# A transformer block on eight cores: attention scores from fp32 to three fp32r passes

## The chip, the cores and the metric

The kernel runs on all 8 cores of one Trainium2 chip, with the same program on each. 16 sequences of 512 tokens are split over the cores, so each core computes two batches and no core needs another's data. The metric is the time of one execution on the chip, in microseconds (us), set by the slowest core.

The engines of a core are TensorE (PE in the profile, PEld for its weight loads), VectorE (DVE), ScalarE (ACT), GpSimd (POOL) and SyncE (SP). Each runs its own instructions in program order and waits on semaphores for the others.

## The reference, cut to what matters

```python
x = x + 0.5 * ffn(layernorm(x), Wr, Wi, Wo)          # 8 experts, top 2, no nonlinearity between Wi and Wo
x = x + attention(layernorm(x), W_qkv, W_o)
x = x + 0.5 * ffn(layernorm(x), Wr, Wi, Wo)

def attention(x, W_qkv, W_o):                         # x: (16, 512, 128), 16 heads of 64
    Q, K, V = einsum('bsm,qhdm->bqhsd', x, W_qkv)     # rotary on the first 32 of the 64 columns of Q and K
    scores = where(causal, -inf, Q @ K.T) / sqrt(64)
    return (softmax(scores) @ V) joined over heads, times W_o.T
```

All data are fp32. For each core there are 2 batches x 16 heads of 512 x 512 causal scores.

## The kernel before

Heads are taken two at a time. A pair lies on the 128 partitions, the first head on rows 0 to 63, the second on rows 64 to 127, so both heads' score matmuls use different halves of the array. A core works through 16 pairs: eight of its first batch, then eight of its second. In the text they are numbered 0 to 15 in that order; in the code `p` runs from 0 to 7 within a batch.

For each pair there are three units of scores, which follow the causal triangle (`UNITS = [[3], [2, 0], [1]]`): unit 0 is the last block of 128 queries against 512 keys, unit 1 is a block against 384 keys and one against 128, unit 2 a block against 256. Each unit of each head has a PSUM bank, five banks in turn.

The way of a pair through the engines:

- `project` (lines 474 to 478) computes Q and K of the pair two ahead, each as three passes in fp32r of high and low parts: `W_hi xT_hi`, `W_lo xT_hi`, `W_hi xT_lo`. VectorE's `rotate` (1056, 1057) multiplies by the cosine table and shuffles for the sine; GpSimd's `sum_rotated` (1264, 1270) multiplies by the sine table and adds. The result lies in `rot`, in three buffers taken in turn, and `qk_sum` tells of it.
- `scores` (498) multiplies rotated queries with rotated keys in fp32, one matmul for each head and block.
- VectorE's `maxima` (1097) adds the causal mask, moves the scores to `probs` and finds the row maxima.
- ScalarE's `exps` (752) takes the exponential and its sum.
- `turn_probs` (512) transposes the probabilities on TensorE, ScalarE's `copy_pt` (764) brings them to `probsT`, which also frees the unit's bank, and `weigh_values` (532) multiplies with V.
- `invert`, `spread_den`, `copy_r` and `normalise` divide by the sums; `out_project` (565) multiplies by `W_o`.

The order of the work is written out by hand: the function `body` of each engine runs over the pairs and calls these steps in a fixed order. On TensorE a pair is: scores of unit 0, transposes of unit 2 of the pair before, Q projection, scores of unit 1, K projection, values of the pair before, transposes of unit 0, scores of unit 2, transposes of unit 1. On VectorE it is: maxima 0, rotation of Q, maxima 1, rotation of K, own work, maxima 2, normalise, invert. On ScalarE: copies of unit 2 of the pair before, exponentials 0, 1, copies of unit 0, copies of unit 1, with exponentials 2 between.

Work of the two expert layers and the layer norms is put between these steps by two tables. `EXTRAS` places matmul units, as V (values), Y1 and Y2 (experts), T (transposes), L (router logits) and O (output projection). `VECTOR` places VectorE's own work: S (layer-norm statistics, line 893), A (`xn`, lines 912 and 918), G (ranking of the router logits, from line 940) and P (gates, 975 to 997). Its places 'b' to 'd' lie between the rotation of K and maxima 2. Work stands there in pair 2 (P, the gates of the second batch's first expert layer), pair 5 (S), pair 9 (A) and pair 13 (P); pair 5 has its `xn` behind maxima 2. GpSimd also adds up expert outputs (1284 to 1294), takes the reciprocal root of the variance (1255), and early on makes the low parts of the weights (`lower_weights`, 1335).

Of the kernel before, what the change touches and what calls it, by code (L numbers as in the profile page):

```python
# [12 lines left out]
P = 128  # L13
# [37 lines left out]


# [138 lines left out]
def build(nc, x, w_qkv, w_o, w_r, w_i, w_out, cos_q, sin_q, cos_k, sin_k, ident_d, rank_d, mask_d, out):  # L191
    outer = ExitStack()
    with outer:
# [23 lines left out]
        with ExitStack() as st:  # L217
            def asb(name, shape, dt=F32):
                return sb(name, shape, dt, st)

            def asem(name):
                return sem(name, st)
# [44 lines left out]
            zeros = asb("zeros", [P, S], F32R)  # L267

# [56 lines left out]
                asem(n) for n in ("pv_ready", "inv_done", "wide_done", "o_done"))  # L325
            O_BANK = 7
# [45 lines left out]
            with nc.Block() as block:  # L372

                @block.tensor
                def _(pe):
# [105 lines left out]
                    def scores(b, p, u):  # L481


                        pair, r = pair_no(b, 0, p), pair_no(b, 0, p) % 3
                        if u == 0:

                            pe.wait_ge(qk_sum, 2 * pair + 2)
                        taken_before = unit_no(pair, u, 1) - len(UNIT_BANKS)
                        if taken_before >= 0:

                            pe.wait_ge(pt_copied, taken_before + 1)
                        if pair == 0 and u == 2:

                            pe.wait_ge(shared_read_dve, shared.read["dve"]("K", 0, 0, 1))
                        for i in UNITS[u]:
                            at, n, q = SCORE_AT[i], (i + 1) * P, slice(i * P, (i + 1) * P)
                            for a in range(2):
                                mm = pe.matmul(unit_bank(pair, u, a)[:, at:at + n], rot[OWN[a], r, 0, q], rot[OWN[a], r, 2, 0:n],  # L498
                                               start=(i == UNITS[u][0]), stop=(i == UNITS[u][-1]), skip_group_check=True)
                                if i == UNITS[u][-1]:  # L500
                                    mm.then_inc(scores_ready, 1)
# [177 lines left out]
                def _(act):  # L679
# [75 lines left out]

                    def copy_pt(b, sh, p, u, heads=(0, 1)):
# [58 lines left out]
                    def body(b, first, last):  # L815
                        for p in range(NPAIR):
# [7 lines left out]
                            exps(b, p, 0)  # L824
                            run(extras(p, "mid", first, last), b, first)
# [30 lines left out]
                def _(dve):  # L856
# [201 lines left out]

                    def first_pair():
# [143 lines left out]
                    def body(b, first, last):  # L1203
                        for p in range(NPAIR):
# [12 lines left out]
                            if started and more:  # L1217
                                rotate(b, nsh, pn, 2)
                            own(b, p, "b", first, last)
# [260 lines left out]
```

## Time and profile before

| | |
|---|---|
| median of three runs | 256.62 us (255.94 to 256.71) |
| profiled execution | 256.27 us |
| its span, slowest core (the others from 252.7) | 254.5 us |
| TensorE busy | 236.0 us, 93% |
| VectorE busy | 186.4 us, 73% |
| ScalarE busy | 158.5 us, 62% |
| GpSimd busy | 125.2 us, 49% |
| granted clock of TensorE, mean of the cores | 0.987 to 0.993 of 2.4 GHz |

The span goes from the first to the last instruction of the core; the execution's time lies 1.8 us above it. A busy share is an average over stages, so it does not tell what sets the end. The chain of work that ended last does: it is followed back from the last instruction to what released each one. Idle time in a row of a timeline stands in brackets with the instruction that ended it.

### The profile page before, as it was taken

Reading aid. Unit: us, or ns where it says so; the run is one execution under the profiler, and the core shown is the slowest. Engines: PE = TensorE matmul, PEld = TensorE weight load, DVE = VectorE, ACT = ScalarE, POOL = GpSimd, SP = SyncE. Lnnn points to the kernel's source line nnn. Section 1 sums busy time; section 2 is a strip of 40 time slices with the busy share of each in tenths; the row PEclk is TensorE's granted clock in tenths of the full one; section 3 lists DMA queues with packets and bytes.
Section 4 is the critical chain, followed back from the end, with each engine's and each line's share of the span. In section 5 each row is a group of like instructions: output and inputs, shape, how many; then the busy total and the mean of one; then the engine's idle time right before and its main releaser. Section 6 shows DMA issues by size and latency. Waiting matters only on the chain.

```text
span 254.5 us, 4465 instructions; the slowest of 8 cores (252.7 to 254.5 us)
## 1 busy us (share of the span) xinstructions
PE 236.0 (93%) x1418; PEld 157.8 (62%) x1418; DVE 186.4 (73%) x629; ACT 158.5 (62%) x488; POOL 125.2 (49%) x124
## 2 busy tenths in 40 slices
PE   7899987799989999989999999999999999999980
PEld 6688755466555757555766675565758556667760
DVE  3497688776997886987766649778585995753596
ACT  2257238377748365677668676778766679682733
POOL 3035449594649767856280807263543340404854
PEclk9999999999999999999999999999999999999996
DMA  6990000000000000000000000000000000000011
GB/s 99 318 331 24 0 0 1 0 3 1 0 4 0 0 3 1 1 3 0 0 3 0 1 3 1 0 3 0 0 4 0 0 3 1 1 3 0 0 41 41
DMA packets 4326, 5.69 MB, mean 22 GB/s; under 512 B 592, under 2 KB 2896, under 8 KB 4176
## 3 DMA queue, kind: packets, MB, share of 16 engines
q1 hardware_dynamic: 3744, 5.22, 7.2%
q10 hardware_dynamic: 560, 0.20, 0.3%
q8 instruction: 11, 0.18, 0.3%
q14 instruction: 11, 0.09, 0.1%
HBM read 4.89 MB, written 0.52 MB: 21 GB/s over the span
## 4 chain that ended last, share of the span: by engine, by line
PE 78%; DVE 8%; ACT 6%; POOL 3%; DMA 2%; issue 2%; SPq 0%; DVEq 0%; POOLq 0%; ACTq 0%
PE banks L498 16%; PE banks L512 14%; PE banks L532 13%; PE banks L565 6%; PE banks L393 5%; PE banks L474 4%; PE banks L386 4%; PE banks L387 3%; PE banks L388 3%; ACT probs L752 3%; PE banks L478 3%; PE banks L475 3%; DMA probsT<-in_L_ffn_Wo_dram 2%; PE banks L545 2%; ACT probsT L764 2%
## 5 line engine op out<-in xcount | busy, mean ns | idle before, releaser
L752 ACT ACTIVATE probs<-probs,negmax 128x512 f32<-128x512 f32 (+3 forms) x128 | 70.6, 556 | 24.3 <-DVE negmax L1097 24.3
L1097 DVE CUSTOM_DVE_ANT_0 probs<-banks,causal 128x512 f32<-128x512 f32 (+3 forms) x128 | 56.0, 485 | 31.0 <-PE banks L498 30.8
L764 ACT ACTIVATE probsT<-banks 128x512 f32<-128x512 f32 (+3 forms) x128 | 48.6, 435 | 31.3 <-PE banks L512 31.0
L1264 POOL TENSOR_TENSOR rot<-rot,tables 128x512 f32<-128x512 f32 x30 | 38.8, 1293 | 59.4 <-DVE rot L1057 58.2
L512 PEld LDWEIGHTS banks<-ident,probs 128*128 128x128 f32 x320 | 34.9, 141 | 29.5 <-ACT probs L752 14.1
L498 PE MATMUL banks<-rot 64*128 64x512 f32 (+3 forms) x256 | 47.2, 468 | 1.7 <-ACT probsT L764 1.7
L512 PE MATMUL banks<-ident,probs 128*128 128x128 f32 x320 | 46.5, 280 | 0.0
L1270 POOL TENSOR_TENSOR rot<-rot 128x512 f32<-128x512 f32 x30 | 38.4, 1281 | 2.4
L532 PE MATMUL banks<-probsT,V 128*64 128x128 f32 (+3 forms) x256 | 38.2, 439 | 0.4 <-ACT probsT L764 0.4
L498 PEld LDWEIGHTS banks<-rot 64*128 64x128 f32 x256 | 20.8, 185 | 18.4 <-ACT probsT L764 8.7
L752 ACT ACTIVATION_READ_ACCUMULATOR probs<-probs,negmax 128x1 f32 x128 | 24.6, 192 | 0.0
L532 PEld LDWEIGHTS banks<-probsT,V 128*64 128x64 f32 x256 | 15.9, 136 | 13.7 <-issue 10.1
L393 PE MATMUL banks<-zeros 128*128 128x512 f32 x82 | 22.5, 420 | 1.3 <-POOL zeros L1340 1.3
L1284 POOL TENSOR_TENSOR Z<-Z 128x512 f32<-128x512 f32 x8 | 10.5, 1318 | 25.8 <-DVE Z L1013 25.6
L1057 DVE STREAM_SHUFFLE rot<-banks 128x512 f32<-128x512 f32 x30 | 22.1, 736 | 0.0
L1056 DVE TENSOR_TENSOR rot<-banks,tables 128x512 f32<-128x512 f32 x30 | 20.6, 686 | 0.5 <-PE banks L478 0.5
L393 PEld LDWEIGHTS banks<-zeros 128*128 128x128 f32 x82 | 16.2, 203 | 4.8 <-POOL zeros L1340 1.3
L474 PE MATMUL banks<-xT_hi,W_hi 128*128 128x512 f32 x32 | 15.2, 475 | 0.9 <-issue 0.9
L565 PE MATMUL banks<-WoT,OT 128*128 128x128 f32 x128 | 15.7, 276 | 0.0
L565 PEld LDWEIGHTS banks<-WoT,OT 128*128 128x128 f32 x128 | 15.1, 192 | 1.0 <-issue 0.8
L386 PE MATMUL banks<-M_hi,xT_hi 128*128 128x512 f32 x32 | 13.7, 428 | 0.4 <-DVE xT_lo L932 0.4
L1335 POOL TENSOR_TENSOR W_lo<-wn,W_hi 128x512 fp32r<-128x512 f32 x6 | 7.7, 1288 | 10.6 <-DVE gate L997 8.9
(103 smaller groups left out, 340.6 us busy)
## 6 DMA issues: line engine op xcount, KB each, us to landing
wn<-in_L_attn_W_qkv_dram SPq DMA_DIRECT2D x1, 1024.0 KB, 7.9
probsT<-in_L_ffn_Wi_dram SPq DMA_DIRECT2D x2, 256.0 KB, 5.1
probsT<-in_L_ffn_Wo_dram SPq DMA_DIRECT2D x2, 256.0 KB, 5.6
wn<-in_L_attn_W_qkv_dram SPq DMA_DIRECT2D x1, 512.0 KB, 10.4
WoT<-in_L_attn_W_o_dram SPq DMA_DIRECT2D x1, 512.0 KB, 11.0
tables<-in_cos_q_dram SPq DMA_DIRECT2D x1, 256.0 KB, 8.2
tables<-in_sin_q_dram SPq DMA_DIRECT2D x1, 256.0 KB, 8.6
tables<-in_cos_k_dram SPq DMA_DIRECT2D x1, 256.0 KB, 8.7
```

Source lines behind the costliest of these rows:

```text
L386: pe.matmul(o, l_hi, r_hi, start=True, stop=False)
L393: pe.matmul(o, zeros[:, 0:P], zeros[:, :], start=True, stop=True)
L474: pe.matmul(o, W_hi[:, w, cols], xT_hi[""][:, :], start=True, stop=False)
L498: mm = pe.matmul(unit_bank(pair, u, a)[:, at:at + n], rot[OWN[a], r, 0, q], rot[OWN[a], r, 2, 0:n], start=(i == UNITS[u][0]), stop=(i == U ...
L512: mm = pe.transpose(unit_bank(pair, u, a)[:, to:to + P], probs[:, a, at:at + P], ident[:, :])
L532: mm = pe.matmul(banks[a * DK:(a + 1) * DK, O_BANK, j * P:S], V[:, j, hd * DK:(hd + 1) * DK], probsT[:, a, j, j * P:S], start=(j == QT - 1 ...
L565: mm = pe.matmul(o[:, i * P:(i + 1) * P], OT[:, p, i * P:(i + 1) * P], WoT[:, p, :], start=(p == pairs[0] and (i == 0 or last and i == QT ...
L752: ex = act.activation(probs[:, a, cols], probs[:, a, cols], ACT.Exp, scale=-1.0, bias=negmax[:, a, i:i + 1], accum_out=den[:, p % 2, i, a: ...
L764: cp = act.activation(probsT[:, a, 0:i + 1, i * P:(i + 1) * P], of.rearrange("p (j c) -> p j c", c=P), ACT.Copy)
L1097: mx = dve.tensor_tensor_reduce(probs[:, a, cols], unit_bank(pair, u, a)[:, at:at + (i + 1) * P], causal[:, S - (i + 1) * P:S], -1.0, 3e38 ...
L1264: pool.tensor_tensor(rot[:, r, n + 1, :], rot[:, r, n + 1, :], tables[:, n + 1, :], ALU.mult).then_inc(sin_done, 1)
L1270: pool.tensor_tensor(rot[:, r, n, :], rot[:, r, n, :], rot[:, r, n + 1, :], ALU.add).then_inc(qk_sum, 1)
```

## The change

From pair 2 on (`WHOLE_PAIRS = 2`), the scores are no longer one fp32 matmul for each head and block, but three fp32r passes: high by high, high by low, low by high, each for both heads, all added up in the same bank. `scores_ready` is told by the last pass.

The high parts are made by ScalarE, one copy of Q and K together (128 x 1024) rounded to fp32r, in `high_qk`; it is called for the next pair, between the exponentials of unit 0 and the other work there. The low parts are made by VectorE, one subtraction of the same size, in `low_qk`, called for the next pair behind the rotation of K and ahead of the own work in place 'b'. Two buffers each, taken in turn. TensorE waits for `parts_low` in place of `qk_sum`; ScalarE waits for `qk_sum`, VectorE for `parts_high`. GpSimd's program is the same.

```diff
+WHOLE_PAIRS = 2
...
+            qk_hi = asb("qk_hi", [P, 2, 2, S], F32R)
+            qk_lo = asb("qk_lo", [P, 2, 2, S], F32R)
...
-                        if u == 0:
+                        if u == 0 and pair < WHOLE_PAIRS:
 
                             pe.wait_ge(qk_sum, 2 * pair + 2)
+                        elif u == 0:
+
+                            pe.wait_ge(parts_low, pair - WHOLE_PAIRS + 1)
...
-                            for a in range(2):
-                                mm = pe.matmul(unit_bank(pair, u, a)[:, at:at + n], rot[OWN[a], r, 0, q], rot[OWN[a], r, 2, 0:n],
-                                               start=(i == UNITS[u][0]), stop=(i == UNITS[u][-1]), skip_group_check=True)
-                                if i == UNITS[u][-1]:
-                                    mm.then_inc(scores_ready, 1)
+                            hi, lo = qk_hi[:, pair % 2], qk_lo[:, pair % 2]
+                            passes = [(hi, hi), (hi, lo), (lo, hi)] if pair >= WHOLE_PAIRS else [None]
+                            for n_, parts in enumerate(passes):
+                                for a in range(2):
+                                    if pair >= WHOLE_PAIRS:
+                                        left, right = parts[0][OWN[a], 0, q], parts[1][OWN[a], 1, 0:n]
+                                    else:
+                                        left, right = rot[OWN[a], r, 0, q], rot[OWN[a], r, 2, 0:n]
+                                    ends = i == UNITS[u][-1] and n_ == len(passes) - 1
+                                    mm = pe.matmul(unit_bank(pair, u, a)[:, at:at + n], left, right,
+                                                   start=(i == UNITS[u][0] and n_ == 0), stop=ends, skip_group_check=True)
+                                    if ends:
+                                        mm.then_inc(scores_ready, 1)
...
+                    def high_qk(b, sh, p):
+
+                        k, r = pair_no(b, sh, p), pair_no(b, sh, p) % 3
+
+                        act.wait_ge(qk_sum, 2 * k + 2)
+                        if k > WHOLE_PAIRS + 1:
+
+                            act.wait_ge(scores_ready, unit_no(k - 2, 2, 1) + 1)
+                        act.activation(qk_hi[:, k % 2, :, :], rot[:, r, 0:3:2, :], ACT.Copy).then_inc(parts_high, 1)
...
                             exps(b, p, 0)
+                            if started and not (last and nsh):
+                                high_qk(b, nsh, pn)
                             run(extras(p, "mid", first, last), b, first)
...
+                    def low_qk(b, sh, p):
+
+                        k, r = pair_no(b, sh, p), pair_no(b, sh, p) % 3
+
+                        dve.wait_ge(parts_high, k - WHOLE_PAIRS + 1)
+                        dve.tensor_tensor(qk_lo[:, k % 2, :, :], rot[:, r, 0:3:2, :], qk_hi[:, k % 2, :, :].bitcast(F32),
+                                          ALU.subtract).then_inc(parts_low, 1)
...
                                 rotate(b, nsh, pn, 2)
+                            sh1, p1 = after(p, 1)
+                            if started and not (last and sh1):
+                                low_qk(b, sh1, p1)
                             own(b, p, "b", first, last)
```

The program's order shows it in three places. On VectorE in pair 2, from the rotation of K to the maxima of unit 2 (written ISA); before:

```order
L1056 TENSOR_TENSOR rot<-banks,tables 128x512
L1057 STREAM_SHUFFLE rot<-banks 128x512
L975 TENSOR_REDUCE total<-expo 128x4
L978 TENSOR_TENSOR rank<-row,col 128x32
L981 RECIPROCAL inv_total<-total 128x4
L984 TENSOR_TENSOR taken<-rank,rank_table 128x32
L988 SCALAR_TENSOR_TENSOR inv_scaled<-inv_total,root 128x4
L992 TENSOR_TENSOR chosen<-expo,taken 128x32
L997 TENSOR_TENSOR gate<-chosen,inv_scaled 128x32
L1097 ISA probs,negmax<-banks,causal 128x256
```

And the same place now, with the line numbers of the changed kernel:

```order
L1085 TENSOR_TENSOR rot<-banks,tables 128x512
L1086 STREAM_SHUFFLE rot<-banks 128x512
L1093 TENSOR_TENSOR qk_lo<-rot,qk_hi 128x1024
L1004 TENSOR_REDUCE total<-expo 128x4
L1007 TENSOR_TENSOR rank<-row,col 128x32
L1010 RECIPROCAL inv_total<-total 128x4
L1013 TENSOR_TENSOR taken<-rank,rank_table 128x32
L1017 SCALAR_TENSOR_TENSOR inv_scaled<-inv_total,root 128x4
L1021 TENSOR_TENSOR chosen<-expo,taken 128x32
L1026 TENSOR_TENSOR gate<-chosen,inv_scaled 128x32
L1134 ISA probs,negmax<-banks,causal 128x256
```

The subtraction stands between the rotation and the gates, and the gates and the maxima follow it. On VectorE in pair 9, before:

```order
L1057 STREAM_SHUFFLE rot<-banks 128x512
L912 TENSOR_SCALAR xn<-X,meanvar 128x128 x4
L1097 ISA probs,negmax<-banks,causal 128x256
L1097 ISA negmax 128x1
L1097 ISA probs,negmax<-banks,causal 128x256
```

The same place now:

```order
L1086 STREAM_SHUFFLE rot<-banks 128x512
L1093 TENSOR_TENSOR qk_lo<-rot,qk_hi 128x1024
L941 TENSOR_SCALAR xn<-X,meanvar 128x128 x4
L1134 ISA probs,negmax<-banks,causal 128x256
L1134 ISA negmax 128x1
L1134 ISA probs,negmax<-banks,causal 128x256
```

Here it stands ahead of the four `xn`. On TensorE, unit 1 of a pair and what follows it (x2 is the two heads), before:

```order
L498 MATMUL banks<-rot 128x384 x2
L498 MATMUL banks<-rot 128x128 x2
L474 MATMUL banks<-xT_hi,W_hi 128x512
L475 MATMUL banks<-xT_hi,W_lo 128x512
L478 MATMUL banks<-xT_lo,W_hi 128x512
```

The same place from pair 2 on:

```order
L515 MATMUL banks<-qk_hi 128x384 x2
L515 MATMUL banks<-qk_lo,qk_hi 128x384 x2
L515 MATMUL banks<-qk_hi,qk_lo 128x384 x2
L515 MATMUL banks<-qk_hi 128x128 x2
L515 MATMUL banks<-qk_lo,qk_hi 128x128 x2
L515 MATMUL banks<-qk_hi,qk_lo 128x128 x2
L480 MATMUL banks<-xT_hi,W_hi 128x512
L481 MATMUL banks<-xT_hi,W_lo 128x512
L484 MATMUL banks<-xT_lo,W_hi 128x512
```

Each matmul has become three; what stands around them keeps its place.

## Rows read from the trace of the kernel before

**Rows 1.** The page, part 4: the chain that ended last, shares of the span.
```profile
PE 78%; DVE 8%; ACT 6%; POOL 3%; DMA 2%; issue 2%; SPq 0%; DVEq 0%; POOLq 0%; ACTq 0%
PE banks L498 16%; PE banks L512 14%; PE banks L532 13%; PE banks L565 6%; PE banks L393 5%; PE banks L474 4%; PE banks L386 4%; PE banks L387 3%; PE banks L388 3%; ACT probs L752 3%; PE banks L478 3%; PE banks L475 3%; DMA probsT<-in_L_ffn_Wo_dram 2%; PE banks L545 2%; ACT probsT L764 2%
```
**Rows 2.** The chain in time order, scores of pair 7: start us, us, what.
```profile
124.27 1.06 PE banks L498 x4
...
126.61 1.07 PE banks L498 x8
...
132.34 0.63 PE banks L498 x4
```
**Rows 3.** Timelines of GpSimd and VectorE, then the chain, pairs 1 to 3.
```profile
58.72 1.29 POOL L1335 TENSOR_TENSOR W_lo<-wn,W_hi 128x512 fp32r<-128x512 f32 x1
...
60.59 0.42 DVE L943 TENSOR_TENSOR ge<-logit 128x256 f32<-128x256 f32 x1
...
72.34 0.41 DVE L1097 CUSTOM_DVE_ANT_0 probs<-banks,causal 128x256 f32<-128x256 f32 x1
...
74.38 0.91 issue
```
**Rows 4.** Timeline of TensorE, end of pair 5: start us, us, ..., idle before and releaser.
```profile
111.75 1.01 PE L406 MATMUL banks<-ident,xn 128*128 128x128 f32 x4 [0.85 <-DVE xn L918]
```
**Rows 5.** Timeline of VectorE, pair 9.
```profile
157.37 1.96 DVE L912 TENSOR_SCALAR xn<-X,meanvar 128x128 f32<-128x128 f32 x4
```
**Rows 6.** Timeline of VectorE, pair 13, and the chain, pair 14.
```profile
206.34 0.41 DVE L1097 CUSTOM_DVE_ANT_0 probs<-banks,causal 128x256 f32<-128x256 f32 x1
...
209.82 3.49 ACT probs L752 x12
```
**Rows 7.** Timeline of TensorE, pairs 6 and 7.
```profile
119.30 1.09 PE L512 MATMUL banks<-ident,probs 128*128 128x128 f32 x8
120.22 0.60 PE L545 MATMUL banks<-ident,inv_wide 128*128 128x128 f32 x4
...
125.98 0.39 PE L475 MATMUL banks<-xT_hi,W_lo 128*128 128x512 f32 x1
126.21 0.40 PE L478 MATMUL banks<-xT_lo,W_hi 128*128 128x512 f32 x1
```
**Rows 8.** Groups of weight loads by form: count, busy us, mean ns, idle before.
```profile
L498 PEld LDWEIGHTS banks<-rot 64*128 64x128 f32 x256 | 20.8, 185 | 18.4 <-ACT probsT L764 8.7 <-issue 4.5 <-POOL rot L1270 0.4
...
L475 PEld LDWEIGHTS banks<-xT_hi,W_lo 128*128 128x128 f32 x32 | 6.1, 190 | 0.2
```
**Rows 9.** Timeline of ScalarE, pairs 1 and 7.
```profile
48.99 0.63 ACT L690 ACTIVATE xT_hi<-xT_full 128x512 fp32r<-128x512 f32 x1 [3.15 <-DVE xT_full L925]
...
126.98 0.72 ACT L752 ACTIVATE probs<-probs,negmax 128x512 f32<-128x512 f32 x1
...
128.69 0.62 ACT L752 ACTIVATE probs<-probs,negmax 128x384 f32<-128x384 f32 x1 [0.91 <-DVE negmax L1097]
...
131.50 1.09 ACT L764 ACTIVATE probsT<-banks 128x512 f32<-128x512 f32 x2 [0.73 <-PE banks L512]
```
**Rows 10.** Timelines of GpSimd and VectorE, pairs 1, 2 and 13.
```profile
48.66 1.28 POOL L1270 TENSOR_TENSOR rot<-rot 128x512 f32<-128x512 f32 x1
49.73 0.76 DVE L932 TENSOR_TENSOR xT_lo<-xT_full,xT_hi 128x512 fp32r<-128x512 f32 x1 [0.77 <-ACT xT_hi L690]
50.02 1.62 POOL L1264 TENSOR_TENSOR rot<-rot,tables 128x512 f32<-128x512 f32 x1
...
68.38 1.26 POOL L1264 TENSOR_TENSOR rot<-rot,tables 128x512 f32<-128x512 f32 x1
68.40 1.30 DVE L984 TENSOR_TENSOR taken<-rank,rank_table 128x32 f32<-128x32 f32 x1
...
203.69 0.19 DVE L984 TENSOR_TENSOR taken<-rank,rank_table 128x32 f32<-128x32 f32 x1
```
**Rows 11.** Timeline of VectorE, pair 7.
```profile
133.00 0.42 DVE L1097 CUSTOM_DVE_ANT_0 probs<-banks,causal 128x256 f32<-128x256 f32 x1 [2.39 <-PE banks L498]
```

More of the change, by code:

```diff
@@ L325, in build @@
                 asem(n) for n in ("pv_ready", "inv_done", "wide_done", "o_done"))
+            parts_high, parts_low = asem("parts_high"), asem("parts_low")
             O_BANK = 7
```

## The prediction

> **What bounds the kernel now.** I read the page's chain of work first, then the same chain in order of time, then the timelines of single engines in three kinds of pairs. A core works through 16 pairs of heads; I number them 0 to 15 in order of execution.
>
> The chain gives TensorE 78% of the span, and its largest line is the scores, 16% [rows 1]. In time order one sees why: in pairs 6 to 8 the chain hardly leaves TensorE, and a pair's scores stand on it as three pieces, one per unit: 1.06, 1.07 and 0.63 us [rows 2]. In such a pair each microsecond off TensorE comes off the end.
>
> Four stretches are different. In pair 2 VectorE computes its gates behind the key rotation and reaches the maxima of the last unit without any idle time before them; after that the chain shows 0.91 us in which TensorE only waits to issue [rows 3]. In pair 5 TensorE waits 0.85 us for VectorE's `xn` [rows 4]. In pair 9 VectorE's four `xn`, 1.96 us, stand between the key rotation and the maxima of the last unit [rows 5]. In pairs 13 and 14 VectorE comes late to the last maxima of 13, and twelve exponential records of 14, 3.49 us, are one link [rows 6]. There TensorE time is not what counts; time on VectorE or ScalarE is.
>
> **What the score matmuls save.** The 512-column and the 256-column unit differ by 1.06 - 0.63 = 0.43 us in the chain, 1.68 ns a column for both heads, and 0.20 us is left as fixed cost. The mixed unit agrees: 0.20 + 512 x 1.68 ns = 1.06 against 1.07 [rows 2].
>
> One fp32r pass of 512 columns takes 0.23 us from start to start (125.98 to 126.21), 0.45 ns a column. A short matmul with its own load of 128 columns takes (120.22 - 119.30) / 8 = 0.115 us [rows 7]; I take that as the least. So, with heads side by side as now and the fixed 0.20 kept:
> - unit 0: 0.20 + 3 x 0.23 = 0.89, saves 0.17;
> - unit 1: 0.20 + 3 x (384 x 0.45 ns + 0.115) = 1.06, saves 0.01, since the three passes of 128 columns are bound by their loads;
> - unit 2: 0.20 + 3 x 0.115 = 0.55, saves 0.08.
>
> Together 0.26 us a pair. No row shows fp32r on half the rows of the array, so two bounds: 0.18 if each pass is 5% slower than these rows, and 1280 x (1.68 - 3 x 0.42) ns = 0.54 if a pass is a quarter of today's column time and loads vanish. I take 0.26, from the nearest rows. A loss needs heads that do not overlap, a rival below.
>
> Here a rule speaks for more. The Trainium skill ("TensorE: Matmul & The Clock Gate", section on the weight-path perf modes) has a load of 128 weights that are not FP32 made fast automatically. If high and low parts counted so, an estimate with 0.45 ns for every column saves 0.44 a pair, and the sum below would be 1.3 lower. In this trace the load of an fp32r part takes 190 ns, that of the fp32 scores 185 [rows 8]: no fast load shows, and I keep 0.26.
>
> Seven pairs are bound by TensorE throughout (4, 6, 7, 8, 11, 12, 15): 7 x 0.26 = 1.8. In pairs 3, 10, 14 and 15 a few tenths more follow from units that start behind another engine; I give them 0.4 in all. Pairs 2, 5, 9 and 13 hang on VectorE and get nothing. Gain 2.2 us.
>
> **What ScalarE's high copy costs.** 14 copies of 1024 elements, each between the exponentials of units 0 and 1. A 512-element copy to fp32r took 0.63 us; an exponential goes from 0.62 at 384 to 0.72 at 512, 0.10 per 128, so 1024 elements come to 0.63 + 0.40 = 1.03, some 0.95 in a queue whose instructions overlap by 0.1. The copy stands where ScalarE idles 0.91 us for the maxima, and the tenth that is left goes into the next gap, 0.73 before the copy of transposed probabilities [rows 9]. Without that cover it would cost 0.95 a pair. Its wait for the rotated sums is met, since GpSimd makes them one pair earlier. In pair 14 VectorE has no rotation to do, the exponentials stand back to back on the chain [rows 6], and all 0.95 counts.
>
> **What VectorE's low part costs.** 14 subtractions of 1024 elements behind the key rotation. The 512-element form, `xT_lo`, took 0.76 us from 49.73, but GpSimd's sum beside it ran until 49.94, which leaves 0.55; two of them make 1.1 [rows 10]. In pair 7 VectorE idles 2.39 us between the key rotation and the maxima of unit 2 [rows 11]. The subtraction hides there, even with a wait of one GpSimd instruction (1.26): 1.1 + 1.26 = 2.36. Held longer, it would cost every pair.
>
> That wait is real. A 32-element `taken` on VectorE took 1.30 us when it started beside a GpSimd product that took 1.26; in pair 13 it took 0.19. The other way, a GpSimd product took 1.62 instead of 1.26 when it started with VectorE's `xT_lo`, started earlier, still open. All of these read two tensors from SBUF, as the new subtraction does [rows 10]. The Trainium skill ("SBUF — State Buffer", "Who interferes with whom") calls it an exclusive lock for a whole instruction. By that alone each of the four subtractions below costs its 1.1 and at most the rest of one GpSimd instruction, 0.2 in pair 2, and the losses would be 4 x 1.3 + 0.95 = 6.15. The rows let me also follow GpSimd's queue, which the subtraction pushes into the operations behind it:
>
> - Pair 2: the subtraction waits 0.2 for GpSimd's running sum and runs 1.1, and GpSimd's three next instructions start 1.0 later. The gates collide with these three as today, so they end 1.1 later. Besides, the low part in pair 1 pushes GpSimd's `W_lo` from 58.72 to about 59.7, ending 61.0, and VectorE's `ge` of 60.59 waits 0.4 for it [rows 3]; from there to pair 3 VectorE hardly pauses. Loss 1.1 + 0.3 = 1.4.
> - Pair 5: the layer-norm statistics stand behind the subtraction, so they, the reciprocal root on GpSimd and the four `xn` come 1.1 later. The scores that start the pair are 0.17 shorter. Loss 0.9.
> - Pair 9: the four `xn` took 1.96, of which one GpSimd instruction is a wait [rows 5]. With the subtraction ahead, GpSimd's next product is due when it ends, and the sum after that meets the third `xn`: between 1.1 (one collision, as today) and 1.1 + 1.26 - 0.2 = 2.2. I take 1.9, since the order of both queues makes it two.
> - Pair 13: as in pair 2, with two GpSimd instructions instead of three, and the small operations after them: 1.0 to 1.4, I take 1.2. Pair 14 starts its maxima that much later.
> - Pair 14, on ScalarE: 0.95.
>
> Loss 1.4 + 0.9 + 1.9 + 1.2 + 0.95 = 6.35 (4.3 to 7.6).
>
> **Sum.** 6.35 - 2.2 = +4.15 on the profiled execution's 256.27 us: 260.4 us. The median of the three timed runs is 256.62, 0.35 above; I stay with the profiled sum and give the 0.35 to the upper end.
>
> **Rivals.**
> - *Faster: the collisions fall apart.* Seven VectorE operations of pairs 2, 5, 9 and 13 show 1.0 to 1.3 us today (three, one, one, two), as `taken` does [rows 10]: some 7 x 1.1 = 8 us of waiting for GpSimd. The subtraction shifts GpSimd's queue against them, and each collision that no longer happens returns 1.1. From four on the change is a gain; with six, 256.27 + 4.15 - 6.6 = 253.8. Against it: GpSimd's instructions stand close behind each other after the rotation, and the operations only move along with them.
> - *No change:* three vanish, or loads vanish (0.54 a pair makes the gain 4.2) and losses are at their low end: 256.3 to 257.1.
> - *Slower by more: the subtraction loses the port to the whole rotation.* If GpSimd's next instruction always goes first, low waits for up to three of them, 3 x 1.26 + 1.1 = 4.9 against 2.39 of idle time [rows 11]; with the first half done, some 1.5 too late in nine ordinary pairs: 260.4 + 13 = 273. Against it the row of 1.62, where the VectorE instruction that had waited went ahead of GpSimd's next [rows 10].
> - *The change doesn't do what it says:* fp32r passes of two heads do not overlap. Six passes in sequence make a pair 3 x 2 x (0.23 + 0.17 + 0.115 + 0.115) + 0.60 = 4.4 instead of 2.76: 14 x 1.6 = 22 beside the losses, about 284. Nothing in the rows asks for it.
>
> **How the numbers follow.** Forecast 0.76; collisions fall apart 0.10; no change 0.08; port lost every time 0.04; no overlap 0.02. Runs of this kernel cannot tell less than about 0.3% from no change, 0.8 us: 255.85 to 257.4. Faster 0.10; same 0.09, with a hundredth of the forecast's low end; slower 0.81. With its terms at their bounds the forecast runs from 256.27 + 4.3 - 4.2 = 256.4 to 256.27 + 7.6 - 1.7 + 0.35 = 262.5. As they won't all lie at one end, I give 257.3 to 262.5, which leaves out the first and the last two rivals and nearly all of no change, with a little of the forecast's own: about 2 in 10, rounded.
>
> **What would show it.** Right: score pieces in the chain of about 0.9, 1.05 and 0.55 us; in ordinary pairs ScalarE's idle time before the exponentials of unit 1 and VectorE's before the maxima of unit 2 nearly gone, with TensorE still the chain; and the starts of pairs 3, 6, 10 and 15 later, counted from those of pairs 2, 5, 9 and 13, by 1 to 2 us each, with VectorE's subtraction and GpSimd's sums ahead of what TensorE waits for. Wrong: score pieces no shorter than now (nothing to set against the losses); waits in ordinary pairs too; or those four stretches no longer than now, in which case my reading of the port failed.

## The result and the profile after

| | before | after |
|---|---|---|
| median of four runs | 256.36 us | 267.51 us |
| range of the runs | 255.94 to 256.71 | 266.85 to 268.3 |
| profiled execution, and its span | 256.27, 254.5 us | 268.3, 266.5 us |

After over before is 1.0437 (95% interval 1.0414 to 1.046): 11.2 us slower, where the prediction had 4.15 and a range that ended at 262.5. The direction was right and the size was not.

The page of the changed kernel, slowest core (core 2). The line `PEclk` is TensorE's granted clock in 40 slices of 6.7 us, in tenths of full speed, the next line shown the shares of the chain; the last two are groups of instructions with busy time and mean ns of one:

```profile
span 266.5 us, 4729 instructions; the slowest of 8 cores (260.1 to 266.5 us)
...
PE 242.6 (91%) x1530; PEld 172.1 (65%) x1530; DVE 207.5 (78%) x643; ACT 172.8 (65%) x502; POOL 136.6 (51%) x124
...
PEclk9999999999968999968999999799999986999997
...
PE 68%; DVE 16%; POOL 6%; ACT 6%; issue 3%; DVEq 0%; POOLq 0%; ACTq 0%
...
L1304 POOL TENSOR_TENSOR rot<-rot,tables 128x512 f32<-128x512 f32 x30 | 49.1, 1636 | 57.3 <-DVE rot L1086 56.1
...
L1093 DVE TENSOR_TENSOR qk_lo<-rot,qk_hi 128x1024 fp32r<-128x1024 f32 x14 | 19.6, 1402 | 0.2 <-ACT qk_hi L781 0.2
```

The same line of the clock in the page before, on its slowest core:

```profile
PEclk9999999999999999999999999999999999999996
```

Two things stand out. VectorE's share of the chain has gone up from 8 to 16% and GpSimd's from 3 to 6%, ScalarE's is 6% as before, and TensorE's is down from 78% [rows 1], as losses on VectorE would make it. And the clock has four dips that were not there. In them the record says 0.50, that is 1.2 instead of 2.4 GHz. The next rows give busy time by engine and the granted clock (the column behind POOL) of the same 6 us, on core 2 and on core 7:

```profile
core 2: us, PE busy (x) PEld busy (x) DVE busy (x) ACT busy (x) POOL busy (x), PEclk, DMA share, GB/s
75.00:81.00 6.00, 5.35 (x20) 3.62 (x20) 5.54 (x18) 3.98 (x10) 3.77 (x5) 0.50 0.00 0
```

```profile
75.00:81.00 6.00, 5.10 (x36) 3.01 (x36) 5.97 (x20) 4.49 (x14) 3.85 (x5) 1.00 0.00 0
```

Core 2 gets 20 matmuls done where core 7 does 36, with nearly the same busy time. A busy share doesn't show a halved clock; the count of instructions does.

To see what each part cost, I took the start of each pair's first score matmul from TensorE's timelines and subtracted. Core 7 was the profiled core before. In the changed kernel it has one stretch at half clock, in pair 14; core 2 has four. The last column is an experiment below in which TensorE multiplies zeros during its longer waits and no core has such a stretch between 55 and 240 us; its zeros ahead of pairs 3 and 14 count for the pair before, so these pairs stand together.

| pairs, us | before, core 7 | after, core 7 | after, core 2 | waits filled, core 2 |
|---|---|---|---|---|
| 4, 7, 8, 11, 12 together | 63.0 | 61.5 | 61.5 | 61.5 |
| 2 and 3 | 26.1 | 27.0 | 29.6 | 27.1 |
| 5 | 11.6 | 13.0 | 13.1 | 13.0 |
| 6 | 11.5 | 11.2 | 13.6 | 11.2 |
| 9 | 12.5 | 14.3 | 14.3 | 14.3 |
| 10 | 10.2 | 10.1 | 11.4 | 10.1 |
| 13 and 14 | 21.7 | 25.5 | 25.7 | 23.9 |
| 15 to the end | 36.5 | 36.2 | 36.2 | 36.3 |

Without the half clock the change adds 4.3 us (last column against the first), close to the 4.15 that was forecast. That holds against core 7, on which the forecast was worked out and whose pairs 2 and 3 took 26.1 us before; the other seven cores took 24.8 there, and from pair 2 on they lose 5.3 to 5.6 us. The half clock adds 2.6 + 2.4 + 1.3 + 1.8 = 8.1 on core 2 in pairs 2 and 3, 6, 10, and 13 and 14, by the unrounded starts, which makes it the slowest.

The falls follow waits of TensorE. Its timeline on core 2 and then on core 7 in pair 3: start, us, instruction, idle time before it and who ended it.

```profile
74.50 1.18 PE L529 MATMUL banks<-ident,probs 128*128 128x128 f32 x4 [1.66 <-ACT probs L769]
76.34 0.77 PE L480 MATMUL banks<-xT_hi,W_hi 128*128 128x512 f32 x1 [0.65 <-issue]
```

```profile
74.42 0.93 PE L529 MATMUL banks<-ident,probs 128*128 128x128 f32 x4 [1.38 <-ACT probs L769]
76.25 0.47 PE L480 MATMUL banks<-xT_hi,W_hi 128*128 128x512 f32 x1 [0.90 <-issue]
```

Both cores wait 2.3 us in two pieces. The first matmul of the Q projection then takes 0.77 us on core 2 and 0.47 on core 7. So the wait alone doesn't decide: the same wait is followed by a fall of the clock on one core and not on another. In this execution a fall followed in 22 places of 32 (5 cores in pair 3, 6 in pair 6, 4 in pair 10, 7 in pair 14). The Trainium skill ("TensorE: Matmul & The Clock Gate", Part 1, on the HAM clock gate) says that what the monitor behind this clock looks at runs free and isn't reset when a kernel starts. Cores that differ agree with that, but no run here moves a wait against the monitor to show it.

### The profile page after: what moved, and what is told of

Read it like the earlier page. It is cut to its first block, busy times and chain, and to the rows that moved or that the text cites. A ratio compares the mean times of both kernels' runs of the same rounds, so it can differ in the third digit from the quotient of the medians.

```text
span 266.5 us, 4729 instructions; the slowest of 8 cores (260.1 to 266.5 us)
## 1 busy us (share of the span) xinstructions
PE 242.6 (91%) x1530; PEld 172.1 (65%) x1530; DVE 207.5 (78%) x643; ACT 172.8 (65%) x502; POOL 136.6 (51%) x124
## 4 chain that ended last, share of the span: by engine, by line
PE 68%; DVE 16%; POOL 6%; ACT 6%; issue 3%; DVEq 0%; POOLq 0%; ACTq 0%
PE banks L515 12%; PE banks L549 11%; PE banks L529 11%; PE banks L399 7%; PE banks L582 5%; PE banks L480 3%; PE banks L392 3%; DVE probs L1134 3%; ACT probs L769 3%; PE banks L393 2%; PE banks L394 2%; PE banks L484 2%; PE banks L481 2%; DVE rot L1086 2%; ACT probsT L791 2%
## 5 line engine op out<-in xcount | busy, mean ns | idle before, releaser
L1304 POOL TENSOR_TENSOR rot<-rot,tables 128x512 f32<-128x512 f32 x30 | 49.1, 1636 | 57.3 <-DVE rot L1086 56.1
L529 PEld LDWEIGHTS banks<-ident,probs 128*128 128x128 f32 x320 | 35.7, 143 | 27.0 <-ACT probs L769 14.1
L529 PE MATMUL banks<-ident,probs 128*128 128x128 f32 x320 | 48.1, 286 | 3.1 <-ACT probs L769 3.0
L549 PE MATMUL banks<-probsT,V 128*64 128x128 f32 (+3 forms) x256 | 40.5, 460 | 0.4 <-ACT probsT L791 0.4
L549 PEld LDWEIGHTS banks<-probsT,V 128*64 128x64 f32 x256 | 16.7, 143 | 14.7 <-issue 11.2
L515 PE MATMUL banks<-qk_hi 64*128 64x512 f32 (+3 forms) x112 | 23.1, 408 | 1.4 <-ACT probsT L791 1.4
L1093 DVE TENSOR_TENSOR qk_lo<-rot,qk_hi 128x1024 fp32r<-128x1024 f32 x14 | 19.6, 1402 | 0.2 <-ACT qk_hi L781 0.2
L515 PEld LDWEIGHTS banks<-qk_hi 64*128 64x128 f32 x112 | 11.4, 200 | 12.9 <-ACT probsT L791 6.8
L515 PE MATMUL banks<-qk_lo,qk_hi 64*128 64x512 f32 (+3 forms) x112 | 19.5, 343 | 0.0
L515 PE MATMUL banks<-qk_hi,qk_lo 64*128 64x512 f32 (+3 forms) x112 | 19.4, 342 | 0.0
L480 PE MATMUL banks<-xT_hi,W_hi 128*128 128x512 f32 x32 | 16.4, 511 | 0.7 <-issue 0.7
```

The lines of the kernel that those rows point to most:

```text
L480: pe.matmul(o, W_hi[:, w, cols], xT_hi[""][:, :], start=True, stop=False)
L515: mm = pe.matmul(unit_bank(pair, u, a)[:, at:at + n], left, right, start=(i == UNITS[u][0] and n_ == 0), stop=ends, skip_group_check=True)
L529: mm = pe.transpose(unit_bank(pair, u, a)[:, to:to + P], probs[:, a, at:at + P], ident[:, :])
L549: mm = pe.matmul(banks[a * DK:(a + 1) * DK, O_BANK, j * P:S], V[:, j, hd * DK:(hd + 1) * DK], probsT[:, a, j, j * P:S], start=(j == QT - 1 ...
L1304: pool.tensor_tensor(rot[:, r, n + 1, :], rot[:, r, n + 1, :], tables[:, n + 1, :], ALU.mult).then_inc(sin_done, 1)
```

## The experiments

Theory A: the losses are those of the forecast, and the waits that they make on TensorE draw its clock down, which the sum left out. Theory B: the three passes themselves draw the clock down, wherever they stand. In the last column a "fall" is one core's stretch at half clock between 55 and 240 us of the profiled execution. The ratios are to runs of the kernel before that were taken beside each kernel, with medians of 256.2 to 256.59 us.

| kernel | median us | over before (95%) | falls |
|---|---|---|---|
| before | 256.36 | | 0 |
| changed kernel | 267.51 | 1.0437 (1.0414 to 1.046) | 22 |
| e1_low_late | 266.3 | 1.0425 (1.0339 to 1.0511) | 21 |
| e2_parts_unused | 265.92 | 1.0374 (1.033 to 1.0417) | 8 |
| e3_parts_once | 257.4 | 1.0034 (1.0014 to 1.0054) | 5 |
| e4_fill | 267.23 | 1.0414 (1.0376 to 1.0452) | 16 |
| e5_fill_early | 261.12 | 1.017 (1.0126 to 1.0213) | 0 |
| e6_select | 255.65 | 0.9969 (0.9945 to 0.9994) | 4 |
| e7_shuffle | 260.39 | 1.0138 (1.0091 to 1.0185) | 10 |
| e8_pool_low | 259.84 | 1.0137 (1.0079 to 1.0196) | 5 |
| e9_select_fill | 254.9 | 0.9937 (0.9914 to 0.9959) | 0 |
| e10_select_five | 255.05 | 0.9941 (0.9925 to 0.9958) | 0 |

**The parts without the passes.** The high and low parts are made and waited for, but the scores stay fp32:

```diff
-                            passes = [(hi, hi), (hi, lo), (lo, hi)] if pair >= WHOLE_PAIRS else [None]
+                            passes = [None]
```

> High and low parts are made as in the changed kernel and waited for, but the scores are computed in fp32 from the rotated queries and keys as before. Theory A (parts cost, passes gain): the gain of about 0.3 us a pair is gone and the losses stay, 269 to 271 us, with the same long TensorE waits and stretches at half clock. Theory B (the passes draw the clock down): the clock stays at 0.99 and the time is 256.4 plus the waits alone, 6 us, so about 262.

Between the two. The cores without a fall show the parts' price alone: pairs 3, 5, 9 and 14 grew by 2.3, 1.2, 1.9 and 2.3 us against the seven cores that agreed before (the first is 1.1 against core 7). Eight falls came with no pass in the kernel, so B can't be the whole cause. They are fewer than 22, but TensorE's waits are shorter here too, as fp32 scores take longer: 1.8 us in pair 3 for 2.3, and 2.1 at the end of pair 5 for 2.5. Whether the passes add to the falls behind a given wait is not shown. The clock on its page:

```profile
PEclk9999999999979999988999999799999999999996
```

**The passes without the parts.** Parts are made for pairs 2 and 3 only, and later scores no longer wait for any (the same condition stands at `low_qk`, and TensorE waits for `qk_sum` again from pair 4 on):

```diff
-                            if started and not (last and nsh):
+                            if started and pair_no(b, nsh, pn) < 4:
                                 high_qk(b, nsh, pn)
...
```

> Parts are made for pairs 2 and 3 only; pairs 4 to 15 run their three passes on these stale parts (this leaves out their high and low parts, so the output differs). It shows the passes without the cost of parts. Theory A: ordinary pairs gain 0.3 us as in the changed kernel, those bound by VectorE little; pairs 1 and 2 still pay for their parts, 2 us in pairs 2 and 3 and perhaps one stretch at half clock there; 255 to 258 us, and from pair 4 on no stretch at half clock and 2 to 3 us less than before. Theory B (passes draw the clock down): half-clock stretches in pairs 5 to 14 too, over 262 us.

As A expected. From pair 4 on all eight cores run three passes with no fall, and most pairs are 0.3 us shorter than before (pair 14 is 0.3 longer). The only dip before the end is in pair 3, behind the subtraction that is left in pair 2:

```profile
PEclk9999999999985999999999999999999999999998
```

Were it the passes, they would have done it here in the twelve pairs from 4 on too. B, the passes by themselves, is out.

**Waits filled with matmuls of zeros.** First attempt: zeros into banks that are free anyway, ahead of the transposes of probabilities in pairs 3 and 14 and ahead of the transposes of `xn` (T) at the end of pairs 5 and 9:

```diff
+FILL_PROBS = {3: 7, 14: 6}
+FILL_QUERY = {3: 3}
+FILL_TURN = {("T", 0, 1): (6, 0, 10), ("T2", 1, -1): (10, 0, 9)}
...
```

> The changed kernel, with TensorE multiplying zeros into a free score bank where it waits: 7 and 3 matmuls in pair 3, 10 before the transposes at the end of pair 5, 9 at the end of pair 9, 6 in pair 14. All waits on VectorE and ScalarE stay. Theory A (what goes beyond the forecast, 267.5 against 260.4, is the clock that falls behind these waits): no stretch at half clock after the first 40 us and before the end, 260 to 262.5 us. Rival C (the waits are longer than forecast and the clock matters little, since TensorE only catches up with VectorE): 265 us or more, with full clock.

Half a miss. Pairs 6 and 10 took 11.2 and 10.1 us in all eight cores, with no fall. The other two fills wait for a bank that only ScalarE's copy frees, and so begin too late (core 7, pair 3):

```profile
75.70 3.35 PE L402 MATMUL banks<-zeros 128*128 128x512 f32 x7 [2.39 <-ACT probsT L808]
```

That is my misplacement, and the clock fell there on all eight cores. The time is where C had put it, but not with a full clock, so this run doesn't decide between A and C. Second attempt, with these two fills ahead of the scores of pairs 3 and 14, into a bank that is free by then:

```diff
-FILL_PROBS = {3: 7, 14: 6}
+FILL_SCORES = {3: 6, 14: 6}
```

> As the first filled kernel, but in pairs 3 and 14 the six matmuls on zeros stand ahead of the scores of unit 0, in the bank that these scores need anyway, so that they wait for nothing that the scores don't wait for; 3 more ahead of the Q projection of pair 3, 10 and 9 at the end of pairs 5 and 9 as before. All waits on VectorE and ScalarE stay. Theory A (beyond the waits it is the clock): no or few stretches at half clock, pair 3 takes 16 us, pair 14 13.8 us in all cores, total 260 to 262. Rival C (the clock matters little): 265 us or more.

As A expected. TensorE's timeline on core 2, in pairs 3 and 5:

```profile
71.89 1.55 PE L402 MATMUL banks<-zeros 128*128 128x512 f32 x6
...
75.37 0.97 PE L402 MATMUL banks<-zeros 128*128 128x512 f32 x3
76.17 0.48 PE L483 MATMUL banks<-xT_hi,W_hi 128*128 128x512 f32 x1
...
110.81 2.54 PE L402 MATMUL banks<-zeros 128*128 128x512 f32 x10
113.60 1.01 PE L415 MATMUL banks<-ident,xn 128*128 128x128 f32 x4 [0.24 <-DVE xn L964]
```

The clock on its page, without a dip until the last slice:

```profile
PEclk9999999999999999999999999999999999999995
```

The Q projection of pair 3 starts at 76.17, against 76.34 on core 2 and 76.25 on core 7 of the changed kernel: the zeros bring nothing forward, and the waits are as long as ever. They only keep TensorE at work. All eight spans are 257.9 to 258.5 us, where they were 260.1 to 266.5. Pair by pair the cores take what a core of the changed kernel takes where it has no fall (pairs 13 and 14, for one, 23.9 us as on core 0), so the 267.51 - 261.12 = 6.4 us between the two kernels are the clock, and what is left is the forecast's 260.4 within 0.3%.

**The subtraction later.** `low_qk` behind `normalise`, out of the way of what VectorE does ahead of the maxima:

```diff
-                            if started and not (last and sh1):
-                                low_qk(b, sh1, p1)
                             own(b, p, "b", first, last)
...
                             normalise(b, p)
+                            if started and not (last and sh1):
+                                low_qk(b, sh1, p1)
```

> VectorE's subtraction stands behind the maxima of unit 2 and the normalisation, no longer ahead of the gates, the statistics and xn; all else as in the changed kernel. Theory A (the loss comes from the subtraction standing ahead of VectorE's own work in pairs 2, 5, 9 and 13, and TensorE's clock then falls behind the longer waits): pairs 5 and 9 lose nothing, pairs 2 and 13 still lose about 1 us each since VectorE has no idle time behind its normalisation there either, pair 14 still its copy on ScalarE; the total is 257 to 260 us against 267.5. Theory B (the three passes themselves draw the clock down, wherever the subtraction stands): above 264 us, with stretches at half clock in every core as in the changed kernel.

A miss, and the time is where B had put it, which the passes without the parts have ruled out above. The subtraction now stands straight before the scores that need it, and TensorE waits for it there (core 3, start of pair 3):

```profile
75.87 0.50 PE L515 MATMUL banks<-qk_hi 64*128 64x512 f32 x2 [1.69 <-DVE qk_lo L1093]
```

Pair 3 fell back to 13.4 us on seven cores, but pairs 2, 5, 6 and 13 grew by 1.6, 2.0, 1.2 and 2.3 (pair 6 with a fall on every core). Pair 9 lost nothing, as expected. The loss moved, and 21 falls remained.

**The same place without the second tensor.** VectorE fills the place of the low part with two shuffles, each of which reads one tensor:

```diff
-                        dve.tensor_tensor(qk_lo[:, k % 2, :, :], rot[:, r, 0:3:2, :], qk_hi[:, k % 2, :, :].bitcast(F32),
-                                          ALU.subtract).then_inc(parts_low, 1)
+                        same = list(range(32))
+                        dve.stream_shuffle(qk_lo[:, k % 2, 0, :], rot[:, r, 0, :], mask=same)
+                        dve.stream_shuffle(qk_lo[:, k % 2, 1, :], rot[:, r, 2, :], mask=same).then_inc(parts_low, 1)
```

> The subtraction of the low part is replaced by two shuffles of 512 elements from the same source (this leaves out the low parts: the passes use the high parts three times, so the output differs). A shuffle reads one tensor; two take 0.61 + 0.74 = 1.35 us against 1.1 for the subtraction alone. If the port shared with GpSimd is part of the loss, GpSimd's product behind the rotation returns from 1.64 to about 1.29 us on average and pair 9 costs 1.3 us instead of 1.8; pairs 3 and 14 stay within 0.5. If the port plays no part, GpSimd's products stay at 1.64 and every pair costs 0.2 more. Total 264 to 268 either way, since the clock falls behind the waits.

Faster than expected. Groups of its page:

```profile
L1305 POOL TENSOR_TENSOR rot<-rot,tables 128x512 f32<-128x512 f32 x30 | 38.9, 1296 | 62.5 <-DVE rot L1086 61.4
...
L1095 DVE STREAM_SHUFFLE qk_lo<-rot 128x512 f32<-128x512 f32 x14 | 10.7, 765 | 0.0
L1094 DVE STREAM_SHUFFLE qk_lo<-rot 128x512 f32<-128x512 f32 x14 | 10.6, 755 | 0.0
```

The two shuffles take 1.52 us together, longer than the 1.40 of the subtraction, and still the one core without a fall, core 7, ends at 255.3 us, 3.0 earlier than in the filled kernel. GpSimd's product is back from 1.64 to 1.30 us. Pairs 2, 3, 5, 9, 13 and 14 lose 1.0 + 1.4 + 1.8 + 2.2 = 6.4 us when the waits are filled. Nearly half of that thus goes with the second tensor: I take it as what the subtraction does to GpSimd, and GpSimd to the operations behind it. The ten falls, six of them in pair 6, are in the 260.39 still. The Trainium skill ("SBUF — State Buffer", "Who interferes with whom") says that a VectorE instruction with at most one SBUF input, outside its 2-port modes, doesn't contend with GpSimd. The trace agrees: GpSimd's product is at 1.30 us with the shuffles.

**The low part on GpSimd**, at the start of the pair before, and the high part on ScalarE at the end of the pair before that; passes in all but pairs 0, 1, 2 and 6:

```diff
-                        dve.tensor_tensor(qk_lo[:, k % 2, :, :], rot[:, r, 0:3:2, :], qk_hi[:, k % 2, :, :].bitcast(F32),
+                        pool.tensor_tensor(qk_lo[:, n % 2, :, :], rot[:, r, 0:3:2, :], qk_hi[:, n % 2, :, :].bitcast(F32),
...
```

> GpSimd makes the low parts, at the start of the pair before they are needed, and ScalarE the high parts at the end of the pair before that; pairs 0, 1, 2 and 6 stay fp32. VectorE does nothing for the parts. Theory A (the loss is VectorE's place in its bound pairs and the clock behind it): ordinary pairs 0.3 us shorter, pairs 3, 5, 9 and 14 lose at most some collisions with GpSimd's longer work, 0.5 each: 253 to 256 us. If the passes or the longer GpSimd work bring their own waits, over 257 us.

A miss. In place of VectorE, ScalarE is now late on these rows of core 7, as its high copy stands ahead of the copies that free the banks. A row of TensorE's timeline, pair 8:

```profile
137.88 0.44 PE L516 MATMUL banks<-qk_hi 64*128 64x384 f32 x2 [0.51 <-ACT probsT L795]
```

And two pieces of its chain (start, us, what), from pair 13 to 14:

```profile
209.69 0.94 ACT qk_hi L785
210.63 0.28 ACT probsT L795
```

**Passes only where TensorE is the bound.** The theory's use: three passes in pairs 4, 5, 7, 8, 9, 11, 12 and 13, so that no part is made in pairs 2, 5, 9, 13 and 14:

```diff
-WHOLE_PAIRS = 2
+PARTS = [4, 5, 7, 8, 9, 11, 12, 13]
...
```

> Three passes only in pairs 4, 5, 7, 8, 9, 11, 12 and 13, whose parts are made in pairs where VectorE and ScalarE have idle time; the others stay fp32 and no parts are made for them. Theory A: no pair is longer than before, five to eight pairs are 0.3 us shorter, no stretch at half clock: 254 to 255.2 us, faster than before. If making parts costs in ordinary pairs too (rival D): 256 us or more.

Nearly: faster than before, by less. Four cores had a fall in pair 6, behind a wait for T that had grown to 1.4 us on all eight: TensorE now came to it 0.3 us earlier, and the `xn` took 2.16 us instead of 1.77 beside GpSimd's sum, so they ended 0.2 later. Pair 5 is thus 0.2 us longer than before, and pair 14 is 0.4 longer. TensorE's timeline on core 2:

```profile
109.67 1.01 PE L412 MATMUL banks<-ident,xn 128*128 128x128 f32 x4 [1.40 <-DVE xn L951]
```

The window behind it, same core, columns as above:

```profile
111.00:114.30 3.30, 3.30 (x11) 1.57 (x7) 2.38 (x6) 1.44 (x4) 0.00 (x0) 0.50 0.00 0
```

Two ways to mend it. One adds a fill there, the other leaves pairs 4, 5 and 13 in fp32:

```diff
+FILL_TURN = {("T", 0, 1): (6, 0, 5)}
...
```

> As e6_select (three passes in pairs 4, 5, 7, 8, 9, 11, 12 and 13 alone), with five matmuls of zeros on TensorE ahead of the transposes at the end of pair 5, where that kernel waits 1.4 us for VectorE's xn and four of its eight cores showed the half clock in pair 6. If the clock is the cost there: pair 6 takes 11.5 us in all eight cores (13.0 to 13.1 in four without the fill), no stretch at half clock before 245 us, and the time falls by what the slowest core then no longer has: 254.6 to 255.4. If the fall has another cause, the four cores stay at 13.0 and the time at 255.65.

```diff
-PARTS = [4, 5, 7, 8, 9, 11, 12, 13]
+PARTS = [7, 8, 9, 11, 12]
```

> Three passes in pairs 7, 8, 9, 11 and 12 alone. Pair 5 keeps its fp32 scores, so TensorE comes to the transposes at the end of pair 5 no earlier than in the kernel before and waits 0.85 us there, not 1.4. If it is the wait that draws the clock down, there is no half clock in pair 6 in any core; pair 4 is 0.3 longer than in e6_select (13.6), pair 13 0.3 longer (10.4) and pair 14 0.4 shorter (11.2). Time 254.9 to 255.6. If the fall of the clock follows the passes themselves wherever they are, pairs 7 to 13 show it: 256 or more.

Both as expected, at 254.9 and 255.05 us, and both faster than either kernel of this case: 1.7 and 1.5 us below the 256.59 of the kernel before beside them. TensorE's timeline of the first, core 2:

```profile
107.30 1.41 PE L400 MATMUL banks<-zeros 128*128 128x512 f32 x5
108.95 1.01 PE L413 MATMUL banks<-ident,xn 128*128 128x128 f32 x4 [0.24 <-DVE xn L961]
```

And the same window:

```profile
111.00:114.30 3.30, 3.30 (x22) 2.10 (x22) 3.30 (x11) 2.88 (x7) 0.29 (x1) 1.00 0.00 0
```

In the same 3.3 us TensorE does 22 matmuls instead of 11. In the second the wait is 0.85 us as before [rows 4], and pair 6 takes 11.5 us in all eight cores. The falls tell these two from the kernel with four; the times alone do not, as the intervals of the ratios overlap.

## Why the prediction was wrong

**What the passes save: right.** The score pieces in the chain of the changed kernel, a pair at full clock, with 0.89, 1.06 and 0.55 forecast, against 1.06, 1.07 and 0.63 before [rows 2]:

```profile
130.85 0.89 PE banks L515 x6
...
133.04 1.01 PE banks L515 x12
...
138.71 0.55 PE banks L515 x6
```

Heads overlap and loads did not vanish. The five pairs bound by TensorE gave 1.5 us where 1.3 was forecast, pairs 6 and 15 another 0.6 for 0.5. (The forecast's lower bound of 0.18 us a pair comes to 0.17 by its own rows; nothing hangs on it.)

**What the parts cost: right in sum on core 7, partly by luck, with one term too small.** Pairs 13 and 14 lost 2.2 us, where 1.2 + 0.95 was said. Pairs 2 and 3 lost 1.0 net on core 7, for 1.4 less what the passes save there, but 2.3 on the seven other cores, where VectorE had one wait for GpSimd fewer before (last section): measured from the pair's start, the maxima that end pair 2 came 1.1 us later than on core 7 before, and 1.4 later on core 2 by the same measure, while `ge` in pair 1 was held by 0.1 (core 2) and not by 0.4. VectorE's timeline in pair 9, core 7 (start, us, instruction):

```profile
158.22 1.35 DVE L1093 TENSOR_TENSOR qk_lo<-rot,qk_hi 128x1024 fp32r<-128x1024 f32 x1
159.50 2.93 DVE L941 TENSOR_SCALAR xn<-X,meanvar 128x128 f32<-128x128 f32 x4
```

and GpSimd's:

```profile
158.57 2.15 POOL L1304 TENSOR_TENSOR rot<-rot,tables 128x512 f32<-128x512 f32 x1
```

The four `xn` take 2.93 for 1.96 [rows 5]: two collisions, not one, and the pair lost 1.8 of the 1.9 forecast. The product that was due as the subtraction ran took 2.15 for 1.29, since it waits the subtraction out. That the waiting VectorE instruction goes ahead of GpSimd's next held too, and the rival of the port lost to the whole rotation fell: the 14 subtractions take 1.40 us on average. An ordinary pair hides them with room to spare, and ScalarE's copy fills its idle time before the exponentials of unit 1, as forecast. Of the 2.39 us that VectorE was idle before the maxima of unit 2 [rows 11] 0.99 is left on core 7, where I had said next to nothing.

Pair 5 was sized too small, 0.9 for 1.4. The subtraction waited for the sum that GpSimd was at and took 1.54 instead of 1.1, and the `xn` then met GpSimd's next sum. VectorE's timeline, core 7:

```profile
108.04 1.54 DVE L1093 TENSOR_TENSOR qk_lo<-rot,qk_hi 128x1024 fp32r<-128x1024 f32 x1
...
112.13 2.16 DVE L947 TENSOR_SCALAR xn<-X,meanvar,rstd 128x128 f32<-128x128 f32 x4 [0.40 <-POOL rstd L1295]
```

and the wait for them on TensorE's:

```profile
113.66 1.01 PE L412 MATMUL banks<-ident,xn 128*128 128x128 f32 x4 [2.53 <-DVE xn L947]
```

**The sum: the step that failed.** It charged every longer wait with its own length and took TensorE's work behind it at the price that it has at full clock. Its rows had no price for anything else: they are from a kernel whose clock stays up until the last slice of its page, with waits of 0.85 and 0.91 us [rows 3, 4]. The changed kernel has waits of 2.3 and 2.5 us in those places, 2.4 at the end of pair 9 and 1.4 in pair 14. The last two on TensorE's timeline, core 2:

```profile
169.40 0.66 PE L412 MATMUL banks<-ident,xn 128*128 128x128 f32 x4 [2.38 <-ACT V L759]
...
217.14 0.94 PE L529 MATMUL banks<-ident,probs 128*128 128x128 f32 x4 [1.38 <-ACT probs L769]
```

Behind these waits TensorE ran at 1.2 GHz for some 3 to 7 us. In the chain of core 2 that reads so, behind T at the end of pair 5 and then in pair 14:

```profile
117.22 1.58 PE banks L515 x5
...
121.12 1.70 PE banks L515 x11
...
220.31 4.46 PE banks L549 x16
```

Pieces of 0.89, 1.01 and 2.30 took 1.58, 1.70 and 4.46. A fall cost 1.3 to 2.6 us; core 2 had four, 8.1 us, and core 7 one, 1.6. None of the rivals had it. The losses were priced as time in which TensorE stands still, and not as time after which it is slower. Of what was to show it, the starts of pairs 6 and 10 did come later, by 1.4 and 1.8 us, and that of pair 15 by 2.2 where the clock stayed up. Pair 3 even started 0.3 earlier: TensorE waits behind its first scores, and the loss stands in pair 3 itself.

What stays open is which cores fall behind a given wait. In pair 3 five of eight did in the changed kernel, two with the scores in fp32 and none in e9_select_fill, where three cores wait 0.9 us and the others not at all. Behind the 1.4 us of e6_select four of eight did. In e4_fill, where TensorE waits 2.39 us in one piece there, all eight did.

## What to carry to other kernels

Price a new wait on TensorE twice: with its length, and with half the clock for what stands behind it; on eight cores the slowest one has had the most falls. Look at the granted clock of each core and count the matmuls of a window, as the busy share hides it. Put a change that saves TensorE time only where TensorE is the bound: three passes in five of sixteen pairs, or in eight with one wait filled, were a gain of 0.6%, in fourteen a loss of 4.4%. A few matmuls of zeros in a wait that can't be avoided kept the clock up here, where they stood ahead of what is waited for and in a bank that was already free.

## What the runs showed of the hardware

A tie of hundredths of a microsecond between VectorE and GpSimd was worth 1.3 us here. Before the change, seven cores took 13.66 us for pair 3 and core 7, the slowest, 14.94. VectorE's `chosen` on core 7 and on core 0, each with the sum that GpSimd begins next to it:

```profile
69.73 1.31 DVE L992 TENSOR_TENSOR chosen<-expo,taken 128x32 f32<-128x32 f32 x1
...
69.73 1.27 POOL L1270 TENSOR_TENSOR rot<-rot 128x512 f32<-128x512 f32 x1
```

```profile
69.48 0.19 DVE L992 TENSOR_TENSOR chosen<-expo,taken 128x32 f32<-128x32 f32 x1
...
69.48 1.33 POOL L1270 TENSOR_TENSOR rot<-rot 128x512 f32<-128x512 f32 x1
```

Both start together. On core 7 `chosen` waits out the sum, on core 0 it goes first. Core 0's span was 253.0 us and is 258.2 with the waits filled, 5.2 more; for core 7, at 254.5 and 258.3, it is 3.8. The forecast was worked out on core 7; that its sum came out as near as 4.3 us is luck to that extent.
